# Self-attention in a four-layer transformer: the second head's transposes and its rounding placed earlier in the slot

**Profiler page.** The page is one execution under the profiler, slowest core; times in us unless marked ns, Lnnn a source line. Parts: engine busy times, 40 slices in busy tenths (PEclk is TensorE's granted clock), DMA queues, the critical chain, the costliest instruction groups (busy, mean ns, idle before and its releaser), DMA issues.

```text
span 3204.8 us, 80365 instructions
## 1 busy us (share of the span) xinstructions
PE 3075.0 (96%) x25640; PEld 2903.9 (91%) x25640; DVE 2567.4 (80%) x6090; ACT 2385.3 (74%) x7928; POOL 2203.6 (69%) x2686
## 2 busy tenths in 40 slices
PE   7999999999999999999999999999999999999898
PEld 6888999998889899999888889999888889999786
DVE  6888888877888788877787878887778888887677
ACT  6778788845787788864778778873778778883555
POOL 6776767777777667777766767777767776777111
PEclk9999999999999999999999999999999999999999
DMA  2000011101000001101000001100100001110200
GB/s 99 21 7 13 7 31 32 32 23 39 21 13 7 13 18 37 32 22 39 28 7 13 13 13 31 38 21 28 39 14 13 7 15 29 32 33 28 80 14 14
DMA packets 94534, 81.15 MB, mean 25 GB/s; under 512 B 76864, under 2 KB 80960, under 8 KB 94272
## 3 DMA queue, kind: packets, MB, share of 16 engines
q1 hardware_dynamic: 92400, 76.23, 8.6%
q10 hardware_dynamic: 1872, 1.62, 0.2%
HBM read 55.26 MB, written 2.10 MB: 18 GB/s over the span
## 4 chain that ended last, share of the span: by engine, by line
PE 71%; ACT 10%; issue 7%; DVE 7%; POOL 3%; DMA 1%; ACTq 0%; POOLq 0%; DVEq 0%; SPq 0%
PE sc L556 7%; PE pj L265 6%; PE pt L539 5%; PE pj L266 5%; PE pj L267 4%; PE pv L265 4%; PE pv L267 3%; PE pv L266 3%; PE po L265 3%; PE pt L945 3%; PE po L266 3%; PE po L267 3%; PE pv L529 3%; PE sc L265 3%; PE sc L267 3%
## 5 line engine op out<-in xcount | busy, mean ns | idle before, releaser
L794 POOL TENSOR_TENSOR prob<-prob,rsum 128x512 f32<-128x512 f32 x512 | 535.5, 1046 | 375.9 <-DVE rsum L702 375.7
L636 ACT ACTIVATE prob<-sc,nmax 128x256 f32<-128x256 f32 x1024 | 477.2, 476 | 215.0 <-DVE nmax L697 214.8
L706 DVE TENSOR_TENSOR ptl<-pt,pth 128x512 fp32r<-128x512 f32 x512 | 352.7, 689 | 135.5 <-ACT pth L622 127.3
L783 POOL TENSOR_TENSOR otl<-otr,oth 128x256 fp32r<-128x256 f32 x512 | 378.3, 739 | 40.2
L697 DVE TENSOR_REDUCE nmax<-sc 128x2 f32<-128x512 f32 x512 | 351.1, 686 | 54.5 <-PE sc L556 47.0
L778 POOL TENSOR_TENSOR oth<-otr,ones 128x256 fp32r<-128x256 f32 x512 | 342.1, 668 | 50.8 <-DVE otr L716 48.7
L622 ACT ACTIVATE pth<-pt 128x512 fp32r<-128x512 f32 x512 | 306.6, 599 | 83.0 <-PE pt L539 75.3
L1029 ACT ACTIVATE prob<-sc,nmax 128x77 f32<-128x77 f32 x1024 | 318.5, 324 | 17.6 <-DVE nmax L1080 10.1
L265 PE MATMUL pj<-hTh,w0h 128*128 128x256 f32 x1024 | 316.2, 309 | 6.3 <-DVE hTl L372 3.4
L529 PE MATMUL pv<-pth,vhl 128*128 128x256 f32 x1024 | 302.1, 318 | 20.4 <-DVE otr L716 13.5
L539 PE MATMUL pt<-ident,prob 128*128 128x128 f32 x2048 | 310.8, 275 | 4.2 <-POOL prob L794 3.1
(11 more groups left out here) (283 smaller groups left out, 12242.4 us busy)
## 6 DMA issues: line engine op xcount, KB each, us to landing
staged<-in_wts SPq DMA_DIRECT2D x83, 512.0 KB, 3.6
kbk<-w0h SPq DMA_DIRECT2D x192, 39.0 KB, 2.0
kbk<-w0l SPq DMA_DIRECT2D x192, 39.0 KB, 2.0
landed<-in_wts SPq DMA_DIRECT2D x11, 512.0 KB, 6.4
kbk<-w1h SPq DMA_DIRECT2D x64, 39.0 KB, 2.0
kbk<-w1l SPq DMA_DIRECT2D x64, 39.0 KB, 2.0
out_y<-otr SPq DMA_DIRECT2D x8, 256.0 KB, 2.1
xres<-in_x SPq DMA_DIRECT2D x1, 1536.0 KB, 9.8
```

Source lines behind the costliest of these rows:

```text
L636: last = act.activation(prob[:, j, q * S:(q + 1) * S], sc[j][:, q * S:(q + 1) * S], ACT.Exp, bias=nmax[:, j, q:q + 1], accum_out=psums[:, ...
L706: dve.tensor_tensor(ptl[:, j, :], pt[j][:, :], f(pth[:, j, :]), ALU.subtract).then_inc(a_pl, 1)
L783: pool.tensor_tensor(otl[:, m, :], otr[:, m, :], f(oth[:, m, :]), ALU.subtract)\
L794: pool.tensor_tensor(v, v, rsum[:, j, 0:2].unsqueeze(2).to_broadcast([P, 2, S]), ALU.mult).then_inc(a_nm, 1)
```

**Old kernel.**

| what | before |
|---|---|
| device time, median of 3 | 3206.99 us (3206.55 to 3207.39) |
| time of the profiled execution | 3206.59 us |
| its span in the trace | 3204.8 us |
| busy share PE / DVE / ACT / POOL | 96% / 80% / 74% / 69% |
| scaling of the probabilities, POOL, line 794 | 512 of 1046 ns, 375.9 us idle before them |
| exponentials, ACT, line 636 | 1024 of 476 ns, 215.0 us idle before them |
| rounding of the transposed probabilities, ACT, line 622 | 512 of 599 ns, 83.0 us idle before them |
| transposes, PE, line 539 | 2048 of 275 ns, 4.2 us idle before them |
| chain that ended last | PE 71%, ACT 10%, issue 7%, DVE 7%, POOL 3% |

**Computes.**

```python
h = _ln(x, ln1_g[i], ln1_b[i])
q, k, v = jnp.split(h @ w_qkv[i], 3, axis=-1)
attn = softmax(einsum('bhqd,bhkd->bhqk', q, k) * SCALE)
out = einsum('bhqk,bhkd->bhqd', attn, v)
x = out.transpose(0, 2, 1, 3).reshape(b, n, h * d) @ w_sa_o[i] + b_sa_o[i] + x
```

**Patch.** On PE the transposes of the second head (`turn(1)`) move from behind the projection of queries and keys to directly behind the scores. On ACT the rounding of the second head (`hi(1)`) moves from behind the first exponential to ahead of it, and the copy of the first head's half of the output (`halves_meet(1, 0)`), which stood beside it, moves behind the rounding of queries and keys. DVE and POOL keep their order.

```diff
@@ a_slot_pe
             if c1:
                 c_slot_pe(pe, c1, 2, "tail")
+            if at(1):
+                turn(1)
             if new and s == A_LN:
                 ln_turn(pe, a.vuses + A_LN_USE, a.lns + 1, vb, v_full, v_free)
...
                 b_qk_pe(pe, 1, b0.uses + 1, b0.lns + 1, 2)
             if at(1):
-                turn(1)
                 out_of(1, 0)
@@ a_slot_act
             if at(1):
                 hi(0)
+                hi(1)
             if new:
                 exp(0)
...
                 ln_raw_act(act, 1 if mode == "last" else 0, a.vuses + A_LN_USE)
-            if at(1):
-                hi(1)
-                halves_meet(1, 0)
...
                 b_qk_act(act, 1, b0.uses + 1, 2)
+            if at(1):
+                halves_meet(1, 0)
             if new and s == 6:
```

**Outcome.** The kernel now needs 0.82% more time.

| | before | after |
|---|---|---|
| device time, median of 6 | 3206.44 us (3204.17 to 3207.39) | 3232.32 us (3231.63 to 3233.24) |
| ratio to before | | 1.0082, 95% interval 1.0069 to 1.0095 |
| span of the profiled execution | 3204.8 us | 3230.5 us |

The change costs 25.9 us. Four sides of the profile show where.

What follows compares the result with a forecast made beforehand. PE was taken to bound the self-attention stretch. Per batch, -0.4 - 0.2 + 0.9 and up to 0.3 on DVE gave about +0.3 us, times 32 batches +9 us: 3216 us, range 3194 to 3240.

Steps and rivals of the forecast that it cites:

- the first exponential comes about 0.4 us late: On ACT: transposes, then the second 0.60 us rounding, must fit ahead of the first exponential, ending at 222.32 instead of 221.95.
- what follows on ACT comes about 0.2 us early: On ACT behind the late first exponential: later work comes about 0.2 us early, useful only where ACT holds scores back.
- An estimated 0.3 us a batch on DVE: On DVE: later first reciprocal and later copy of the first head's half cost 0.3 us a batch, partly on the path.
- The sum of +0.3 us: Net loss per batch: -0.4 - 0.2 + 0.9, and up to 0.3 on DVE; times 32 batches, +9 us.
- PE loses 0.47 us in each of two slots waiting for POOL: On PE: moved transposes wait from 221.12 until POOL delivers the second head's probabilities at 221.59, in about two of eight slots.
- at most 0.4 us a batch is won where ACT holds the scores back: At the next scores, as at 220.21 with 0.67 us of waiting: a gain in about two of eight slots.
- 6.0 us in 11 waits over 24 slots: On PE over a self-attention stretch: the scores' total waiting, read as hardly any, so PE bounds the kernel.
- the idle hole: On ACT ahead of the first maximum: 20.8 us in 24 waits, 0.87 us a slot, only partly free for the rounding.
- the projection's opening gets cheaper by a few hundredths: On PE after the scores: a few hundredths cheaper in a slot, an estimated 0.2 us a batch.
- The strongest way to the other side: Ring closes faster, 0.67 us waits go, second exponential ends early enough: 0.5 us a batch gained, 3191 us; faster 0.27.

**Why the prediction was right in its direction and too small in its size.**

The prediction was 3216 us, a loss of 9 us; measured were 3232.32, a loss of 25.9 us. That is inside the range given, 3194 to 3240, but in its upper part, and the steps fared differently. Two errors of size worked against each other, which is luck: the new wait for POOL was priced too high, by 0.4 us a batch, and the delay on DVE too low, by more than twice that.

The main cause of the loss is that the second rounding now holds the first exponential back (2.10 us after the scores instead of 1.73), and that on DVE the first reciprocal, which needs this exponential, stands ahead of other work in slots 1, 2 and 3: the layer-norm statistics, the residual add and the layer-norm apply. With the order of before kept in these three slots alone the kernel took 3206.6 us, 24.7 us less of a loss; with nothing but the reciprocal moved behind that work it took 3201.4 us, while the same move in the kernel before gave only 2.9 us.

- **That the first exponential comes about 0.4 us late** held: 0.35 to 0.37 us in slots 1 to 4 and 6, more in the others, 0.77 in slot 7. That what follows on ACT comes about 0.2 us early was too little in most slots: the second exponential starts 0.5 us earlier in slots 0 to 3 and 6, and 0.1 to 0.3 in the others. With the rounding put back behind the exponential and all else kept, the kernel took 3213.9 us, 17.4 us less of a loss.
- **"An estimated 0.3 us a batch on DVE", not all of it on the path**: this is the term that was mis-sized. The sum of +0.3 us is -0.4 - 0.2 + 0.9 already, so it held nothing for DVE. It measured +0.29, +0.35 and +0.24 us in slots 1, 2 and 3, 0.88 us a batch, 28 us in 32 batches. The delay does not end with the reciprocal's own reader, the scaling on POOL; it is passed to everything behind the reciprocal in DVE's program, and in these slots that is what PE waits for: in slot 2 for the residual add, in 1 and 3 for the first head's sum, which stands behind the statistics or the apply and the second head's remainder. In slot 3 the traces show a second way: the layer-norm apply runs beside POOL's scaling and ends 0.15 us after it in both kernels, and the scaling starts 0.22 us later because its reciprocal does. The Trainium skill, in "PSUM — Partial Sum Buffer", section "Engine vs sequencer instructions", states that the queues of ScalarE, VectorE and GpSimdE are strict FIFO. These traces agree: the residual add started 3.35 us after the scores behind the reciprocal and 2.94 us ahead of it.
- **That PE loses 0.47 us in each of two slots waiting for POOL** held in kind and was too large in size: the transposes start 0.41 us late in slot 7 and 0.21 in slot 5, and the slots grow by 0.33 and 0.17. With the order of before in slots 5 and 7 alone the kernel took 3221.2 us, 10.1 us less of a loss, where 0.9 us a batch would have been 29. About 5 of the missing us went to slot 0, which then grew by 0.16 us a batch.
- **That at most 0.4 us a batch is won where ACT holds the scores back** was a little low for one slot and wrong for the other. The reading behind it, 6.0 us in 11 waits over 24 slots, counts the same stalls twice, once for PE's matmuls and once for its weight loads; the matmuls waited 2.3 us in all, 0.67 us at the start of each slot 7 and 0.15 at the start of slot 5. Slot 6 won 0.53 us; with the change in slot 6 alone the kernel took 3190.8 us, 14.2 us less than before. With the rounding back behind the first exponential everywhere slot 6 still won 0.43 us, since ACT no longer waited for the transposes ahead of the rounding; the idle hole gave only 0.1. Slot 4, where ACT also held the scores back (the 0.15 us), lost 0.09: there the copy of the first head's half, now behind the rounding of queries and keys, makes DVE's sum start at 5.10 instead of 4.79 us, and PE's second product waits for it. The kernel with the rounding back agrees: its sum starts at 5.22 us and its slot 4 takes 6.43 instead of 6.30. These are readings of traces; the copy was not moved by itself.
- **That the projection's opening gets cheaper by a few hundredths** agrees with the traces: the output projection starts 3.31 instead of 3.35 us after the scores in slots 1 and 3. The estimated 0.2 us a batch do not show in the slots: besides slot 6 only slot 0 got shorter, by 0.11 us, and no run took that apart.
- **The strongest way to the other side**, 3191 us with the waits of the scores gone and the transposes not waiting, named a real effect, the waits of the scores that go: it is what slot 6 does. It failed because of what the same change does in slots 1, 2, 3, 5 and 7. That slot 6 alone took 3190.8 us, so near to 3191, is partly chance, as the 0.5 us a batch was meant for all slots together.

The parts do not add up exactly: 24.7 + 10.1 - 14.2 is 20.6 of 25.9 us. The growth of slot 0 once slots 5 and 7 are short, 0.16 us a batch or about 5 us, fills most of the gap.

**What to carry to other kernels.**

An idle hole on one engine is not free for work that ends after the hole does (here by 0.35 us): ask what the first instruction behind it feeds, and follow that reader's program, not just the reader. An in-order engine passes a late operand on to unrelated work that stands behind it, so an instruction with slack should stand behind the work that has none. Where slots of a pipeline have different extra work, judge and make a reordering slot by slot: here the same edit lost 0.35 us in one and won 0.53 in another, and in slot 6 alone it gave 14.2 us. And ask which idle time a reordering really removes: in that slot 0.43 of the 0.53 us came from the wait for the transposes behind the first exponential, and only 0.1 from the hole ahead of it that the change aimed at.

**What the runs showed that I had not expected.**

A wait that the profile lists can grow while the kernel gets faster: with the reciprocal moved, PE's wait for POOL ahead of the transposes rose from 28.2 to 38.2 us, and the time fell from 3232.3 to 3201.4 us. The growth is in slot 2, 0.30 us a batch: with its reciprocal late in slot 1, POOL scales later, and the second head's transposes wait. What the edit took away was larger, among it PE's wait of 0.73 us a batch for the residual add. And taking a known wait away gave back less than its size: slots 5 and 7 shrank by 0.48 us a batch, and slot 0 grew by 0.16.
